# Loads, paces and a tail rearranged in a two-stage attention kernel on one core

## The chip, the cores and the metric

One of the cores of one Trainium2 chip runs the whole kernel. The metric is device time in microseconds (us) of one execution; lower is better. The engines are TensorE (PE, with its weight loads as PEld), VectorE (DVE), ScalarE (ACT), GpSimd (POOL) and SyncE (SP, which here only issues DMAs). ACT and POOL issue DMAs too.

## The reference, cut to what matters

Input x is 4 batches of 2048 tokens of 256 values. It is layer-normalised, and two branches are added to x: a sparse attention and a small feed-forward part.

```
xn = layernorm(x)
q, k, v = xn @ w.T + b                    # 16 heads of 16
idx = relu((xn @ wqi.T + bqi) @ (xn[:A] @ wki.T + bki).T)   # A = 1920
top = top_k(idx, 64)                      # 64 keys of the first 1920 per token
scores = q . k[top] * 0.25, and q . k[last 128] with a mask
out = softmax(scores) @ [v[top], v[last 128]]
x + out @ wo.T + bo + ffn(xn)
```

## The kernel before, in words

The tokens are cut into 16 chunks of 512. Each stage is one block: every engine has its own written-out instruction stream, and the streams meet through semaphores. Nothing plans the order at run time; it is the order in which each engine's function issues.

**Stage one** (`phase_one`) loads and transposes the weights, then handles the 16 chunks in the order 3, 0, 1, 2, 4, ... (`STAGE_ONE`). Per chunk PE transposes the normalised x (L864), projects it (L870 the hidden layer's input, L878 q and k, L887 v, L894 index), takes norms (L903) and does the feed-forward part (L912, L920). ACT drains with L640 to L677, DVE with L773 to L804 and takes the next chunk's moments (L725 to L732) and normalises it (L740). POOL splits the rest of q and k into bf16 parts (L598, L600). q and k are stored as three bf16 parts, values and the residual as f32, all in HBM. From the third chunk on, work of stage two's first chunk is done beside it (`EARLY_SLOTS`): window maxima (L271, L286) and the first index selections.

The setup ahead of the first chunk: SP issues the four weights, the two index weights, then x of the first chunk, then small tables (L499 to L509). ACT issues 14 more table loads (L610 to L621). POOL makes the identity (L570, L572), presets `v_out` (L574) and presets rows 96 to 98 of `keys` for two groups of heads (`ones_rows`, L239). PE waits for all of `w_loaded`, transposes weights (L826, L829) and spreads three bias rows (L830 to L832) into seven PSUM banks. DVE waits for all tables too, builds `w2_diag` (L706), waits for PE once (`setup_pe`), copies seven banks out (L711 to L715), and only then reads x (L725); ACT's square root (L629) follows, then L737 and L740.

**Stage two** (`phase_two`) takes the chunks in order. A chunk has 64 steps: four groups of four heads (a quad) times 16 key tiles. Per step PE writes the mask into scores (L1217, for the first 15 key tiles), adds queries times keys (L1309), and weighs the values of the step before (L1260); ACT takes the exponentials (L1096). DVE does top-64 selection for tiles of later chunks (L345, L347, L353), one operation per step. `SLOTS` gives single steps of a chunk a further job in the PSUM bank `misc`: "norm" (transpose one quad's output, L1225; DVE divides, L1111 and L1113), "turn" (transpose back, L1231; DVE copies, L1121), "proj" (output projection of half a chunk, L1240; DVE adds the residual, L1128), all three for the chunk before, and "window" (L271, L286) and "shift" for the chunk after. The window jobs start at step 16 of a chunk, and the first of them waits for the next chunk's queries (`q_loaded`). After the last chunk a tail runs the same norm (4), turn (2) and proj (2) jobs one after another in `misc`, and SP stores 512 rows.

At the start of stage two the quads 0 and 1 of `keys` and `v_sb` are there; POOL presets (L239) and loads quads 2 and 3 (L248 six key loads, L256 thirteen value loads each). In batch 0 these loads are issued back to back; in the batches 1 to 3 `load_keys` and `load_values` get a count in `before`, and POOL waits for each key load, and for each of four groups of value loads, to land ahead of the next. SP's loads of the next chunk's queries (L307) wait in that way in every chunk:

```
for n, (dst, src) in enumerate(stacked(...)):
    if before is not None and n > 0:
        queue.wait_ge(loaded, before + 16 * n)
    queue.dma_start(dst, src).then_inc(loaded, 16)
```

Of the kernel before, what the change touches and what calls it, by code (L numbers as in the profile page):

```python
# [10 lines left out]
P = 128  # L11

TOKENS = BATCH * SEQ
CHUNK = 512
# [96 lines left out]
SLOTS = misc_jobs()  # L111
JOBS = []
for chunk in range(CHUNKS):
    wanted = [s for s in sorted(SLOTS) if needed(chunk, *SLOTS[s])]
    JOBS.append({s: (n, *SLOTS[s]) for n, s in enumerate(wanted)})

# [268 lines left out]
def phase_one(nc, select, x_rows, wq, bq, wk, bk, wv, bv, wo, bo, wqi, bqi, wki, bki, Win, bin_, W1, b1, W2, b2,  # L385
# [18 lines left out]
    with ExitStack() as ctx:  # L404
# [53 lines left out]
        over = sb("over", [1, 1])  # L458
        bank = [ctx.enter_context(nc.psum_tensor(f"bank{i}", [P, CHUNK], f32)) for i in range(RING)]

        w_loaded, ffn_loaded = sem("w_loaded"), sem("ffn_loaded")
        x_loaded = [sem(f"x_loaded{u}") for u in range(2)]
# [8 lines left out]
        TABLES, FFN_TABLES = 20, 6  # L471
# [25 lines left out]
        def _(sp):  # L497
            for i, w in enumerate((wq, wk, wv, wo)):
                sp.dma_start(w_nat[:, i], w.rearrange("(t p) c -> p t c", p=P)).then_inc(w_loaded, 16)  # L499
            sp.dma_start(wi_nat[0:INDEX_DIM], wqi).then_inc(w_loaded, 16)  # L500
            sp.dma_start(wi_nat[INDEX_DIM:P], wki).then_inc(w_loaded, 16)
            sp.dma_start(x_in[:, 0], x_rows[bass.ds(STAGE_ONE[0] * CHUNK, CHUNK)].rearrange("(t p) d -> p t d", p=P)).then_inc(x_loaded[0], 16)
            for i, b in enumerate((bv, bo, bout)):
                sp.dma_start(rows[:, i], b.rearrange("(o n) -> o n", o=1)).then_inc(w_loaded, 16)
# [64 lines left out]
        def _(pool):  # L569
# [5 lines left out]
            pool.wait_ge(ident_ready, 3)  # L575
            for q in range(QUADS // 2):
                pool.wait_ge(select.ones_ready, q) if q > 0 else None
                select.ones_rows(q)
            pool.wait_ge(select.ones_ready, QUADS // 2)
            pool.wait_ge(setup_dve, 2)  # L580
            def block_of(k, m, u):
# [12 lines left out]
                for i in range(2):  # L594
                    for c in range(CC):
# [5 lines left out]
                                                ALU.subtract).then_inc(third_part, 1)  # L601

# [4 lines left out]
        def _(act):  # L607

            for i in range(2):
                act.dma_start(win[:, :, i], Win.rearrange("(t p) m -> p t m", p=P)).then_inc(w_loaded, 16)  # L610
                half = slice(i * FFN_M, (i + 1) * FFN_M)
                act.dma_start(wout[half], Wout).then_inc(w_loaded, 16)
# [3 lines left out]
            for i in range(2):  # L616
                half = slice(i * FFN_M, (i + 1) * FFN_M)
                js = slice(i * PAIRS_J, (i + 1) * PAIRS_J)
# [65 lines left out]
        def _(dve):  # L684
# [20 lines left out]
            for j in range(PAIRS_J):  # L705
                nc.vector.tensor_scalar(w2_diag[:, j], ident2[:], w2_c[:, j:j + 1], None, ALU.mult)  # L706
# [662 lines left out]
```

## Time and profile before

| | |
|---|---|
| runs | 3039.1, 3046.05, 3046.14 us; median 3046.05 |
| profiled execution | 3044.01 us, its span 3041.8 us |
| busy | PE 96%, DVE 89%, ACT 77%, POOL 11% of the span |
| stage one | first chunk starts on PE at 28.57, last PE work of it at 449.71 |
| stage two | first PE work at 456.15 |
| last chunk | its last value matmuls start at 3019.50; the tail ends with the store issued at 3038.57 |

Times inside the profile count from the start of the span. A row of the timeline gives start, duration, engine, source line, operation, output and input, count, and in brackets the idle time ahead of it and what ended it. Adjacent instructions of one kind are merged in a row. The rows behind the argument come further down.

### The profile page before, as it was taken

Reading aid. Unit: us, or ns where it says so; the run is one execution under the profiler, and the core shown is the slowest. Engines: PE = TensorE matmul, PEld = TensorE weight load, DVE = VectorE, ACT = ScalarE, POOL = GpSimd, SP = SyncE. Lnnn points to the kernel's source line nnn. Section 1 sums busy time; section 2 is a strip of 40 time slices with the busy share of each in tenths; the row PEclk is TensorE's granted clock in tenths of the full one; section 3 lists DMA queues with packets and bytes.
Section 4 is the critical chain, followed back from the end, with each engine's and each line's share of the span. In section 5 each row is a group of like instructions: output and inputs, shape, how many; then the busy total and the mean of one; then the engine's idle time right before and its main releaser. Section 6 shows DMA issues by size and latency. Waiting matters only on the chain.

```text
span 3041.8 us, 102307 instructions
## 1 busy us (share of the span) xinstructions
PE 2924.4 (96%) x47064; PEld 1080.2 (36%) x47064; DVE 2695.1 (89%) x2541; ACT 2348.6 (77%) x2607; POOL 323.9 (11%) x453
## 2 busy tenths in 40 slices
PE   6888988999999999999999999999999999999998
PEld 3444442333333333333333333333333333333332
DVE  4499967999999999999999999999999999999600
ACT  3545557888888888888888878888888888888886
POOL 3323333000000121000000220000002210000000
PEclk9999999999999999999999999999999999999999
DMA  3657446120212352211113440212123512021100
GB/s 111 159 144 179 138 150 89 16 52 17 52 29 47 73 89 39 42 24 38 38 36 63 73 84 18 45 18 52 29 56 66 90 38 46 18 42 26 23 16 9
DMA packets 284947, 180.38 MB, mean 59 GB/s; under 512 B 179315, under 2 KB 274326, under 8 KB 284502
## 3 DMA queue, kind: packets, MB, share of 16 engines
q1 hardware_dynamic: 268246, 139.97, 21.8%
q0 software_dynamic: 14368, 33.38, 5.8%
q8 instruction: 380, 6.23, 0.9%
q14 instruction: 65, 0.53, 0.1%
q10 hardware_dynamic: 1888, 0.28, 0.1%
HBM read 86.26 MB, written 55.05 MB: 46 GB/s over the span
## 4 chain that ended last, share of the span: by engine, by line
DVE 50%; PE 33%; issue 2%; ACT 0%; DVEq 0%; ACTq 0%
DVE index_scores L347 22%; DVE top L345 21%; PE scores L1309 12%; PE outs L1260 11%; PE scores L1217 4%; DVE maxima L286 4%; PE misc L1240 2%; DVE left_out L353 1%; PE scores L1204 1%; PE misc L1225 1%; PE misc L1231 1%; PE misc L271 0%; DVE normed L1113 0%; ACT probs L1096 0%; DVE shift_rest L295 0%
## 5 line engine op out<-in xcount | busy, mean ns | idle before, releaser
L1096 ACT ACTIVATE probs<-scores 128x1024 f32<-128x1024 f32 x2048 | 1980.5, 1024 | 404.2 <-PE scores L1309 402.4
L345 DVE MAX8 top<-index_scores 128x8 f32<-128x1920 f32 x512 | 1104.5, 2157 | 11.0 <-issue 0.7
L347 DVE MATCH_REPLACE8 index_scores<-top,index_scores 128x1920 f32<-128x1920 f32 x512 | 1097.0, 2143 | 0.0
L1309 PE MATMUL scores<-queries,keys 99*32 99x512 bf16 x16384 | 1074.0, 382 | 0.0
L1260 PE MATMUL outs<-probs,v_sb 128*17 128x512 f32 x8192 | 1063.1, 593 | 6.3 <-issue 4.7
L1309 PEld LDWEIGHTS scores<-queries,keys 99*32 99x32 bf16 x16384 | 350.5, 96 | 476.8 <-issue 252.6
L1217 PE MATMUL scores<-masks,exclude_diag 32*32 32x512 bf16 x15360 | 422.0, 386 | 9.8 <-issue 9.8
L1217 PEld LDWEIGHTS scores<-masks,exclude_diag 32*32 32x32 bf16 x15360 | 133.9, 88 | 557.7 <-ACT probs L1096 446.7
L1260 PEld LDWEIGHTS outs<-probs,v_sb 128*17 128x17 f32 x8192 | 216.3, 98 | 249.6 <-ACT probs L1096 31.9
L286 DVE TENSOR_REDUCE maxima<-misc 128x4 f32<-128x512 f32 x256 | 173.4, 677 | 34.7 <-PE misc L271 32.9
L271 PEld LDWEIGHTS misc<-window_keys,queries 96*32 96x32 bf16 (+1 forms) x3904 | 79.9, 95 | 199.1 <-issue 131.8
L1078 ACT ACTIVATE index_scores<-scores 128x960 f32<-128x960 f32 x116 | 112.6, 970 | 39.9 <-PE scores L1204 39.9
L1111 DVE RECIPROCAL inverse<-misc 128x16 f32<-128x16 f32 x64 | 15.7, 245 | 131.8 <-PE misc L1225 131.8
L271 PE MATMUL misc<-window_keys,queries 96*32 96x128 bf16 (+1 forms) x3904 | 102.3, 219 | 28.7 <-DVE maxima L286 23.2
L1204 PE MATMUL scores<-index_k,index_q 64*128 64x480 f32 x464 | 124.8, 615 | 0.0
L232 POOL DMA_DIRECT2D index_k<-index_qk x8 | 4.2, 527 | 1073.8 <-PE scores L1204 1065.7
L878 PE MATMUL bank<-xnT,wT 128*128 128x512 f32 x256 | 118.2, 605 | 0.0
L256 POOL DMA_DIRECT2D v_sb<-values x182 | 96.2, 537 | 140.2 <-DMA v_sb<-values 85.6
L248 POOL DMA_DIRECT2D keys<-k_parts x84 | 44.3, 529 | 534.0 <-DMA keys<-k_parts 275.8
L662 ACT ACTIVATE keys<-sT,b_c,w_c 128x512 f32<-128x512 f32 x128 | 97.4, 819 | 0.0
L353 DVE TENSOR_SCALAR left_out<-index_scores 128x1920 bf16<-128x1920 f32 x64 | 74.2, 1159 | 2.1
L600 POOL TENSOR_TENSOR parts<-keys,parts 128x512 bf16<-128x512 f32 x64 | 74.1, 1158 | 5.1
(104 smaller groups left out, 1329.1 us busy)
## 6 DMA issues: line engine op xcount, KB each, us to landing
queries<-q_parts SPq DMA_DIRECT2D x96, 256.0 KB, 4.2
keys<-k_parts POOLq DMA_DIRECT2D x84, 256.0 KB, 4.7
q_parts<-parts SPq DMA_DIRECT2D x32, 384.0 KB, 3.3
k_parts<-parts SPq DMA_DIRECT2D x32, 384.0 KB, 2.8
keys<-in_L_attn_x_dram SPq DMA_DIRECT2D x18, 512.0 KB, 3.9
values<-v_out SPq DMA_DIRECT2D x16, 544.0 KB, 5.1
residual<-res SPq DMA_DIRECT2D x16, 512.0 KB, 3.2
y<-residual SPq DMA_DIRECT2D x16, 512.0 KB, 4.6
```

The source lines that it names most:

```text
L271: mm = self.nc.tensor.matmul(self.misc[c:c + width, j * WINDOW:(j + 1) * WINDOW], queries[0:STACK, 4 * q + j, t * P + c:t * P + c + width] ...
L286: self.nc.vector.reduce_max(self.maxima[:, t, 4 * q:4 * q + 4], self.misc[:, :].rearrange("p (h w) -> p h w", h=4), mybir.AxisListType.X). ...
L345: self.nc.vector.max(self.top8[:, :], self.index_scores[p][:, :]).then_inc(self.topk_step, 1)
L347: self.nc.vector.match_replace(self.index_scores[p][:, :], self.top8[:, :], self.index_scores[p][:, :], -1.0)\
L353: self.nc.vector.tensor_scalar(self.left_out[:, :], self.index_scores[p][:, :], 0.0, None, mybir.AluOpType.is_ge)\
L878: mm = nc.tensor.matmul(out_bank(f"{name}{o}")[:, :], wT[:, i, c, o * P:(o + 1) * P], xnT[:, c], start=c == 0, stop=c == CC - 1)
L1078: nc.scalar.activation(select.index_scores[p][:, :].rearrange("p (a c) -> p a c", a=2)[:, :, i * PIECE:(i + 1) * PIECE], scores[:, buf * 2 ...
L1096: nc.scalar.activation(probs[s % 2][:, 2 * h:2 * h + 2], scores[:, buf * 2 * CHUNK:(buf + 1) * 2 * CHUNK] .rearrange("p (a s) -> p a s", a ...
L1204: mm = nc.tensor.matmul(score_bank(turn, half)[:, 0:PIECE], select.index_q[p][rows, :], select.index_k[rows, i * PIECE:(i + 1) * PIECE], s ...
L1217: nc.tensor.matmul(score_bank(turns_before(n, s) + j // 2, j % 2)[to, :], exclude_diag[at, at], masks[u][at, tile, :], start=True, stop=False)
L1260: mm = nc.tensor.matmul(outs[32 * j:32 * j + V_COLS, :], v_sb[:, q, j, kt * V_COLS:(kt + 1) * V_COLS], probs[s % 2][:, j], start=kt == 0, ...
L1309: mm = nc.tensor.matmul(score_bank(turn, j)[c * BLOCK:(c + 1) * BLOCK, :], keys[0:ROWS, head, at:at + BLOCK], queries[u][0:ROWS, head, :], ...
```

## The change

- **Setup.** SP issues x of the first chunk ahead of the weights. The weights get a semaphore of their own (`nat_loaded`), the three bias rows another (`rows_loaded`). PE waits for the weights only, and signals after every bank. DVE takes the moments of x and normalises it first, then copies each bank out as it comes. ACT issues 6 tables, does the square root, and then issues the 8 others (`wout`, `w1`, `b1`, `w2`, two halves each). `w2_diag` is made after the second signal to PE, and PE waits for it (a third) only at the first L912.
- **Preset of `keys`.** The two `ones_rows` of POOL move from the setup to the ends of the first two chunks of stage one, behind their last L600.
- **Stage two's first loads.** The key and value loads of quads 2 and 3 in batch 0 get `before=0`.
- **Last chunk.** Norm jobs of its quads 0, 1 and 2 run inside it, at steps 18, 34 and 50, and one turn at step 36. The tail is one norm, one turn and two projs, of which the second goes to the bank `scores` and doesn't wait for the first to be drained. The last store is split into two of 256 rows.
- A flag is computed in one instruction less.

```diff
+LAST_SLOTS = {KEY_TILES + 2: ("last_norm", 0), 2 * KEY_TILES + 2: ("last_norm", 1), 2 * KEY_TILES + 4: ("last_turn", 1),
+              3 * KEY_TILES + 2: ("last_norm", 2)}
...
+            sp.dma_start(x_in[:, 0], x_rows[...]).then_inc(x_loaded[0], 16)
             for i, w in enumerate((wq, wk, wv, wo)):
-                sp.dma_start(w_nat[:, i], ...).then_inc(w_loaded, 16)
+                sp.dma_start(w_nat[:, i], ...).then_inc(nat_loaded, 16)
...
-            pool.wait_ge(ident_ready, 3)
-            for q in range(QUADS // 2):
-                pool.wait_ge(select.ones_ready, q) if q > 0 else None
-                select.ones_rows(q)
-            pool.wait_ge(select.ones_ready, QUADS // 2)
...
+                if k < QUADS // 2:
+                    pool.wait_ge(third_part, 4 * k + 4)
+                    select.ones_rows(k)
+                    pool.wait_ge(select.ones_ready, k + 1)
...
+            act.wait_ge(norm_step, 3)
+            nc.scalar.activation(std[:, :], var_eps[:, :], ACT.Sqrt).then_inc(std_ready, 1)
+            for i, half in enumerate(halves):
+                act.dma_start(wout[half], Wout).then_inc(w_loaded, 16)
+                act.dma_start(w1_c[half], W1[:, js[i]]).then_inc(ffn_loaded, 16)
+                act.dma_start(b1_c[half], b1[:, js[i]]).then_inc(ffn_loaded, 16)
+                act.dma_start(w2_c[half], W2[:, js[i]]).then_inc(ffn_loaded, 16)
...
             take_moments(0, 0, 1)
+            dve.wait_ge(ident_ready, 2)
...
             normalise(0, 0)
+            for i in range(4):
+                dve.wait_ge(setup_pe, i + 1)
...
+            dve.wait_ge(w_loaded, 16 * TABLES)
+            nc.vector.tensor_scalar(bq_c[:], bq_raw[:], SCALE, None, ALU.mult)
+            dve.wait_ge(setup_pe, 7)
+            step(nc.vector.tensor_copy(bo_b[:], bank[6][:, 0:DIM]))
...
-                select.load_keys(pool, k_parts, 0, q, keys_loaded[q])
-                select.load_values(pool, 0, q, keys_loaded[q])
+                select.load_keys(pool, k_parts, 0, q, keys_loaded[q], 0)
+                select.load_values(pool, 0, q, keys_loaded[q], 0)
...
             last = jobs_before(CHUNKS)
-            for q in range(QUADS):
-                fill_norm(last + q, CHUNKS, q)
-            for c in range(CC):
-                fill_turn(last + QUADS + c, c)
-            for half in range(2):
-                fill_proj(last + QUADS + CC + half, half)
+            fill_norm(last, CHUNKS, QUADS - 1)
+            fill_turn(last + 1, 0)
+            fill_proj(last + 2, 0, misc, last_normedT)
+            pe.wait_ge(exps_done, SCORE_BUFS + turns_before(CHUNKS, 0))
+            fill_proj(last + 2, 1, scores, last_normedT)
```

## Rows read from the trace of the kernel before

**Rows 1.** The chain of waits: shares of the span by engine.

```profile
DVE 50%; PE 33%; issue 2%; ACT 0%; DVEq 0%; ACTq 0%
```

**Rows 2.** Stretches: length, busy time (instructions) per engine, clock, DMA share, GB/s.

```profile
640.00:2880.00 2240.00, 2214.17 (x40116) 777.23 (x40104) 2181.24 (x1826) 1853.41 (x1950) 133.28 (x252) 1.00 0.24 45
2880.00:3020.00 140.00, 139.22 (x2464) 45.13 (x2448) 4.13 (x8) 119.47 (x126) 0.00 (x0) 1.00 0.03 10
```

**Rows 3.** Timeline of the setup: start, duration, instruction, count, idle before it.

```profile
2.48 7.11 POOL L239 MEMSET keys<- 3x4096 f32 x2
2.54 3.54 DVE L698 CAST ident_b<-ident 128x128 bf16<-128x128 f32 x1 [1.47 <-POOL v_out L574]
8.60 0.62 ACTq L621 DMA_DIRECT2D w_c<-in_L_ffn_W_dram  x1
11.95 3.65 PE L826 MATMUL bank<-ident,keys 128*128 128x128 f32 x16 [11.95 <-DMA b_c<-in_L_ffn_b_dram]
13.10 1.39 DVE L706 TENSOR_SCALAR w_diag<-ident,w_c 128x64 f32<-128x64 f32 x8 [3.48 <-DMA w_c<-in_L_ffn_W_dram]
18.91 1.89 DVE L711 TENSOR_SCALAR wT<-bank 128x512 f32<-128x512 f32 x3 [4.35 <-PE bank L832]
22.82 1.41 DVE L725 BATCH_NORM_STATS2 stats<-keys 128x6 f32<-128x256 f32 x4 [0.43 <-DVE bo_b L715]
25.34 1.28 ACT L629 ACT_TABLE_LOAD   x1 [25.34 <-DVE var_eps L732]
26.87 0.18 DVE L737 RECIPROCAL rstd<-std 128x4 f32<-128x4 f32 x1 [1.63 <-ACT std L629]
28.57 1.94 PE L864 MATMUL bank<-ident,xn 128*128 128x128 f32 x8 [9.69 <-DVE xn L740]
```

**Rows 4.** The loads' rate, as a stretch of the setup.

```profile
2.00:9.00 7.00, 0.00 (x0) 0.00 (x0) 6.43 (x5) 0.00 (x0) 6.88 (x3) 1.00 1.01 279
```

**Rows 5.** PE's timeline: where the second and third chunk of stage one begin.

```profile
54.77 1.04 PE L864 MATMUL bank<-ident,xn 128*128 128x128 f32 x8
77.10 1.04 PE L864 MATMUL bank<-ident,xn 128*128 128x128 f32 x8
```

**Rows 6.** The chain of waits in stage two's first steps.

```profile
472.95 4.70 issue
487.16 2.99 issue
...
508.80 0.25 PE misc L271 x16
```

**Rows 7.** Who waited for whom, 454 to 510: total, times, longest.

```profile
DVE maxima L286 <- PE misc L271: 17.0, 1, 17.0
```

**Rows 8.** Key loads of POOL, KB and median landing: 465 to 495, then 1080 to 1160.

```profile
keys<-k_parts POOLq DMA_DIRECT2D x6, 256.0 KB, 15.3
...
keys<-k_parts POOLq DMA_DIRECT2D x11, 256.0 KB, 4.7
```

**Rows 9.** POOL's timeline: the paced loads of one quad in batch 1.

```profile
1122.43 0.52 POOL L248 DMA_DIRECT2D keys<-k_parts  x1
1166.50 2.09 POOL L256 DMA_DIRECT2D v_sb<-values  x4 [2.58 <-DMA v_sb<-values]
```

**Rows 10.** A norm job and a proj job inside the last chunk, in the chain.

```profile
2876.92 0.59 PE misc L1225 x4
2904.08 1.73 PE misc L1240 x32
```

**Rows 11.** Timeline of the tail.

```profile
3020.48 0.66 PE L1225 MATMUL misc<-ident,heads_out 128*128 128x128 f32 x4
3029.69 3.64 PE L1240 MATMUL misc<-woT,heads_out 128*32 128x256 f32 x32 [0.79 <-DVE heads_out L1121]
3037.85 0.69 DVE L1128 TENSOR_TENSOR y<-misc,y 128x512 f32<-128x512 f32 x1 [3.76 <-PE misc L1240]
```

**Rows 12.** A stretch of the tail: granted clock third from the end.

```profile
3027.00:3028.00 1.00, 0.21 (x2) 0.22 (x2) 0.69 (x1) 0.00 (x0) 0.00 (x0) 0.70 0.00 0
```

More of the change, by code:

```diff
@@ L111 @@
 SLOTS = misc_jobs()
+LAST_SLOTS = {KEY_TILES + 2: ("last_norm", 0), 2 * KEY_TILES + 2: ("last_norm", 1), 2 * KEY_TILES + 4: ("last_turn", 1),
+              3 * KEY_TILES + 2: ("last_norm", 2)}
 JOBS = []
 for chunk in range(CHUNKS):
-    wanted = [s for s in sorted(SLOTS) if needed(chunk, *SLOTS[s])]
-    JOBS.append({s: (n, *SLOTS[s]) for n, s in enumerate(wanted)})
+    slots = {s: job for s, job in SLOTS.items() if needed(chunk, *job)}
+    if chunk == CHUNKS - 1:
+        slots.update(LAST_SLOTS)
+    JOBS.append({s: (n, *slots[s]) for n, s in enumerate(sorted(slots))})
 def job_position(chunk, kind, arg):
@@ L607, in _ @@
         def _(act):
-            for i in range(2):
+            halves = [slice(i * FFN_M, (i + 1) * FFN_M) for i in range(2)]
+            js = [slice(i * PAIRS_J, (i + 1) * PAIRS_J) for i in range(2)]
+            for i, half in enumerate(halves):
                 act.dma_start(win[:, :, i], Win.rearrange("(t p) m -> p t m", p=P)).then_inc(w_loaded, 16)
-                half = slice(i * FFN_M, (i + 1) * FFN_M)
-                act.dma_start(wout[half], Wout).then_inc(w_loaded, 16)
                 act.dma_start(bin_c[half], bin_.rearrange("(p o) -> p o", o=1)).then_inc(w_loaded, 16)
@@ L814, in _ @@
             step(nc.vector.reduce_max(bound_max[:], bound[:], AX.X))
-            step(nc.vector.tensor_scalar(over[:], bound_max[:], (SPREAD_LIMIT / 2) ** 2, None, ALU.is_gt))
-            step(nc.vector.tensor_copy(flag[:], over[:]))
+            step(nc.vector.tensor_scalar(flag[:], bound_max[:], (SPREAD_LIMIT / 2) ** 2, None, ALU.is_gt))
         @block.tensor
@@ L1181, in _ @@
             last = jobs_before(CHUNKS)
-            for q in range(QUADS):
-                drain_norm(last + q, QUADS * (CHUNKS - 1) + q, q)
-            for c in range(CC):
-                drain_turn(last + QUADS + c, c)
-            for c in range(2):
-                drain_proj(last + QUADS + CC + c, CHUNKS, c)
+            drain_norm(last, QUADS * CHUNKS - 1, QUADS - 1)
+            drain_turn(last + 1, last_normedT[:, 0])
+            drain_proj(last + 2, CHUNKS, 0)
+            drain_proj(last + 3, CHUNKS, 1, scores)
         @block.tensor
@@ L1232, in fill_turn, with fill_proj @@
                 tr.then_inc(misc_filled, 1)
-            def fill_proj(count, half):
+            def fill_proj(count, half, to=misc, turned=normedT):
                 pe.wait_ge(misc_drained, count)
```

120 lines of the change are left out of this document (63 added, 57 removed).

## The prediction

> **What bounds the kernel now.** I read the chain of waits first. It says 50% DVE and 33% PE [rows 1], so two engines share the span, and the question is where each of them sets the pace. The stretches answer it [rows 2]: from 640 to 2880 DVE is busy for 2181 of 2240 us and has next to no wait, so the long stage goes at DVE's selection; from 2880 to 3020 DVE has 4 us of work and PE has 139 of 140 us, so the last chunk goes at PE. Its 64 steps start at about 2.2 us each. Three places remain where neither engine is full: the setup, the first steps of stage two, and the tail. The change works on these three. Whatever ends earlier at one of them moves all that follows, since every later start hangs on semaphores and not on a time of day.
>
> **Setup.** In the timeline of the setup [rows 3] one thing follows another: PE starts on the weights at 11.95, when the last table has landed; DVE starts to drain at 18.91, when all seven banks are filled; x is touched at 22.82 and PE starts the first chunk at 28.57. x was asked for with the weights and had landed long before.
>
> After the change, worked out in the old span's time:
> - x goes first. Loads ran at 279 KB per us in 2 to 9 [rows 4]. x has 524 KB: 1.9 us at that rate from about 2, so it lands near 4.5.
> - Moments took 22.82 to 25.34, the table load and square root to 26.87, reciprocal and normalising to 28.57 [rows 3]: 2.5, 1.55 and 1.7 us. So the square root is done near 8.5 and xn near 10.2.
> - PE now waits for x and weights, 524 + 1180 KB, with 131 KB of ACT's queue beside: 1835/279 = 6.6 us from 2, so 8.8 with the landing.
> - PE's setup took 11.95 to 18.91, 7.0 us [rows 3]: now to 15.8. The drains were 7 in 18.91 to 22.39, 0.5 us each; six of them now lie beside PE's work and one behind it: 0.5 us, and 0.1 for the handover. PE starts the first chunk at 16.4, against 28.57: **12.2 us**.
> - The late tables. ACT issues 8 loads behind the square root, 0.62 us each [rows 3]. The last one of before was issued at 8.60 and used at 13.10, 4.5 us later [rows 3]. `wout`, the fifth, is issued at 11.0 and lands by 15.5, just ahead of the 15.8 at which DVE wants it. The eighth is issued at 12.8 and lands by 17.3; ACT drains its first bank after four of the eight transposes, 1.0 us at their 1.94 [rows 3], at 17.4. Both are hidden by a hair: I take nothing, and 2 us as the bound. `w2_diag`, 1.4 us on DVE, lies beside PE's projections; without that cover it would cost its 1.4.
> - The page DMA: Bandwidth & Descriptors of the Trainium skill (its part on the two cost components of a DMA) gives a fixed cost of about 2.0 us and adds the bytes. By that, as an estimate, the eighth table lands at 15.4 and the tables could not hold anything up, and the sum stays as it is; by the row they are within 0.3 us of doing so. The row had the second x load beside it, so I count the row as the upper bound.
> - PE's clock. The first chunk took 28.57 to 54.77, 26.2 us, the second 22.3 [rows 5], and the first eight transposes 1.94 against 1.04 us [rows 3, 5], which is the 1.2 GHz level against 2.4. The setup's work of PE and its first chunk had 9.7 us of idle between them; now they have under 1 us. Some of the 3.9 us comes back. Bounds 0 and 3.9, and I take **2.5**, nearer the upper since the idle goes nearly whole.
> - The preset of `keys`, 3.55 us each [rows 3], goes to the ends of chunks one and two on POOL, behind its last L600; POOL's next work there waits for a residual store that ends later, so POOL loses nothing. But DVE's CAST that met this preset took 3.54 us [rows 3]. DVE's normalising L740 will meet it and end some 2.4 us later; behind it wait the second value drain, the norms and the residual add, which have 2 us of slack before PE's last product. What is left delays the residual store, and behind that on SP stand the first queries' loads of chunk three. Cost 0 to 1, I take **0.5**.
>
> Setup: 12.2 + 2.5 − 0.5 = **14.2 us**; bounds 9 (no clock, tables 2 late, preset 1) and 17 (weights 1 us sooner, whole clock).
>
> **First steps of stage two.** The chain has two pauses of PE that no engine ended, 4.70 at 472.95 and 2.99 at 487.16 [rows 6]. They lie where POOL's back-to-back loads of quads 2 and 3 fill the DMA engines: a key load of 256 KB takes 15.3 us to land there and 4.7 where the same loads are paced [rows 8]. The same PE code runs beside the paced loads of batches 1 to 3 without a pause in the chain. So I take it that PE's own instruction loads stand in the queues behind them. Two or three steps behind each pause run at the lower clock; I put that at 2 us a pause, an estimate from a step of 2.2 us [rows 2] of which most doubles for one step. So PE can be at step 16's window job 7.7 + 4 us, and with rounding 12 us, earlier than 508.80 [rows 6], at 496.7. DVE sat and waited 17.0 us for exactly this job, until 509.08 [rows 7], so it had been ready at 492.1; nothing else stands ahead of it. It resumes at 496.9, and from there on it is the bound: **12.2 us**. Two bounds: 8 (the pauses alone), 17 (DVE ready at 492.1).
>
> What is late next: the job also wants the next chunk's queries, six paced loads. At some 5.2 us each (the 4.7 of [rows 8] and the issue) from about 455 they are there at 486, ahead of 492. And quad 2 and 3 land later. A paced quad takes from 1122.43 to 1168.6 to issue [rows 9], 46 us, and 2.5 to land. POOL's preset ahead of them starts with the stage, so the loads start near 457.5; quad 2 is there at 506, and after its preset of 3.5 quad 3 at 556. They are wanted at steps 32 and 48, not before 456 + 48 x 2.2 = 562 [rows 2].
>
> **Last chunk and tail.** Three norms and one turn move into the chunk that goes at PE. A norm there adds 0.59 us to the chain [rows 10]: 4 x 0.59 = 2.4 lost. DVE is idle there, its part is free.
> In the tail the first norm began at 3020.48 on quad 0, which ACT had long saved [rows 11]; now it must wait until quad 3 is saved, which I put 0.8 us later, at 3021.3. From 3020.48 to 3029.69 there were four norms and two turns, 1.5 us each [rows 11]; one norm and one turn bring the first projection to 3024.3. Before, it began at 3029.69 and took 3.64, twice the 1.73 of the same job in the chunk [rows 10, 11]; the granted clock fell in the slice 3027 to 3028 [rows 12], after 7 us in which PE was half idle. The new projections begin 3 us ahead of that and run back to back, so I take 1.9 each, ended at 3028.1, and the last DVE add at 3028.9 against 3038.54: 9.6 us. Were both at the lower clock, they would end at 3031.6 and the gain be 6.2. The last store has half the rows, 262 KB less: 0.9 us at 279 KB per us [rows 4]. Together 9.6 + 0.9 − 2.4 = **8.1 us**; bounds 4.7 and 8.5. The flag's missing instruction lies beside the last residual store: nothing.
>
> **The sum.** 14.2 + 12.2 + 8.1 = 34.5 us off the profiled execution, 3044.0 (span 3041.8 and 2.2 around it): 3009.5. The median of the runs shown is 2 us above that execution, and the lowest run 5 below it, so the profiled one is a fair middle. I forecast **3010**. Differences under 0.3%, 9 us, can't be told from no change here.
>
> **The rivals.**
> - *The pauses stay.* What speaks for it: a pause is called "issue", which names no cause. Against it: those pauses sit in the two stretches with full DMA engines, and nowhere from 640 on. Gain 14.2 + 8.1 = 22.3: **3022**. The page Runtime: NRT & Kernel Launch of the Trainium skill (Instruction fetch mechanics) has instructions fetched ahead by the sequencer's own DMA queue with the cost mostly hidden, a stall coming with a taken branch. By that these straight-line pauses would be no fetches, and this rival would hold. Chance 0.12.
> - *The setup gives half.* Weights behind x land later than the mean rate says, or the late tables hold ACT's first drain; a wait for a table takes the place of the wait for all tables. At 5 us late and no clock gain: 34.5 − 7.5 = 27: **3017**. Chance 0.12.
> - *Slower: quad 3 late.* If a paced load lands not after 4.7 but near the 15.3 us of the crowded stretch [rows 8], a quad's ten paced steps take 153 us, and quads 2 and 3 are there at 611 and 767, the second 200 us behind its step. PE, and with it DVE, would wait: **3180**. It decides from the point where quad 3 is later than 562 + 34 = 596, which is 6.9 us a step against 4.6 in [rows 9]. What speaks for it is only that the queries' loads run beside the first 30 us, as they do in batch 1. Chance 0.04.
> - *As forecast*, all three at their terms: 0.72.
>
> **How the numbers follow.** The likeliest case spans from all upper bounds, 3044 − 17 − 17 − 8 = 3002, to about 3020 with two terms at their lower ends. The range is 3001 to 3023: it takes in the first two rivals. Faster by more than 9 us in all but the slow rival and a remnant: 0.93; within 9: 0.03; slower 0.04.
>
> **What would show it.** PE's first L864 of stage one at 16 to 17; its second at about 39.5. No "issue" pause over 1 us in the first 16 steps of stage two, DVE's wait for the first window job near 5 us, and a key load of POOL in that stretch landing in 5 us. Quads 2 and 3 loaded ahead of steps 32 and 48. In the tail one norm, one turn, and projections of 1.9 us at clock 1.00; from the start of the last value matmuls to the end of the last add 9.4 us, where it was 19.0. The prediction is wrong if a pause stands there in spite of short landings, if the first chunk waits for `w_loaded`, or if DVE after the first window job shows waits of its own, for then the gain of its earlier start is given back.

## The result, and the profile after

| | before | after |
|---|---|---|
| median, four runs each | 3043.44 us (3039.1 to 3046.14) | 3012.97 us (3010.48 to 3013.57) |
| profiled execution, and its span | 3044.01, 3041.8 | 3013.22, 3011.3 |

The ratio after to before is 0.9904, with a 95% interval of 0.9892 to 0.9915: about 1% faster. The forecast was 3010, so the time came within 3 us of it. Of the 34.5 us forecast for the profiled execution 30.8 came, 30.5 of them inside the span. In a later comparison the same two kernels gave a ratio of 0.9924, 3017.40 against 3041.02 us, a gain of 23.6 us only. The terms behind the total didn't all hold either, and the page alone doesn't tell it. The page of the kernel after, its busy time:

```profile
PE 2914.7 (97%) x47064; PEld 1076.2 (36%) x47064; DVE 2698.5 (90%) x2540; ACT 2349.5 (78%) x2607; POOL 325.7 (11%) x453
DVE 50%; PE 33%; issue 2%; ACT 0%; DVEq 0%; ACTq 0%
```

The second line is its chain of waits: the shares of [rows 1] again. They hardly move when 30 of 3040 us go. The timeline of the setup after, as in [rows 3]:

```profile
0.75 0.44 SPq L503 DMA_DIRECT2D keys<-in_L_attn_x_dram  x1
5.20 1.40 DVE L704 BATCH_NORM_STATS2 stats<-keys 128x6 f32<-128x256 f32 x4 [4.13 <-DMA keys<-in_L_attn_x_dram]
9.92 3.65 PE L831 MATMUL bank<-ident,keys 128*128 128x128 f32 x16 [9.92 <-DMA wi_nat<-in_L_attn_wki_dram]
15.80 1.05 PE L841 MATMUL bank<-rows,ones 1*128 1x256 f32 x2
16.89 0.42 DVE L743 COPY bo_b<-bank 128x256 f32<-128x256 f32 x1 [1.21 <-PE bank L841]
17.77 1.94 PE L874 MATMUL bank<-ident,xn 128*128 128x128 f32 x8 [0.92 <-DVEq L748]
43.77 1.04 PE L874 MATMUL bank<-ident,xn 128*128 128x128 f32 x8
59.83 5.34 DVE L719 TENSOR_SCALAR xn<-keys,mean_var,rstd 128x256 f32<-128x256 f32 x4
60.85 3.54 POOL L244 MEMSET keys<- 3x4096 f32 x1
66.10 1.04 PE L874 MATMUL bank<-ident,xn 128*128 128x128 f32 x8
68.44 0.60 SPq L560 DMA_DIRECT2D residual<-res  x1
98.17 1.04 PE L874 MATMUL bank<-ident,xn 128*128 128x128 f32 x8
```

Three things are to be seen. The first chunk starts at 17.77 instead of 28.57. It takes 26.00 us to the second chunk's start at 43.77, where before it took 26.20 [rows 3, 5]: the lower clock's cost is still there. And the normalising of the third chunk took 5.34 us beside POOL's preset, after which that chunk took 32.07 us (66.10 to 98.17), against 31.16 before.

At the start of stage two the waits of 430 to 500 have, where [rows 6, 7] had two pauses and 17.0 us:

```profile
POOL keys L253 <- DMA keys<-k_parts: 23.6, 5, 4.9
PE scores L1234 <- issue: 6.0, 1, 6.0
DVE maxima L291 <- PE misc L276: 5.0, 1, 5.0
```

Columns are total, times, longest. The 6.0 is the start of the stage, which is there before and after; no other "issue" wait of PE is left. POOL waits for each key load, at most 4.9 us. The tail, which answers to [rows 11], and the slices of a microsecond that answer to [rows 12]:

```profile
2998.19 1.05 PE L1277 MATMUL outs<-probs,v_sb 128*17 128x512 f32 x8 [0.78 <-ACT probs L1111]
3000.05 0.63 PE L1242 MATMUL misc<-ident,heads_out 128*128 128x128 f32 x4 [0.81 <-ACT heads_out L1084]
3001.48 0.66 PE L1248 MATMUL misc<-ident,normed 128*128 128x128 f32 x4 [0.81 <-DVE normed L1128]
3002.93 3.40 PE L1257 MATMUL misc<-woT,heads_out 128*32 128x256 f32 x32 [0.78 <-DVE heads_out L1136]
3006.15 1.90 PE L1257 MATMUL scores<-woT,heads_out 128*32 128x256 f32 x32
3008.13 0.69 DVE L1143 TENSOR_TENSOR y<-scores,y 128x512 f32<-128x512 f32 x1 [1.03 <-PE scores L1257]
```
```profile
3001.00:3002.00 1.00, 0.52 (x4) 0.42 (x4) 0.42 (x1) 0.00 (x0) 0.00 (x0) 1.00 0.00 0
3003.00:3004.00 1.00, 1.00 (x12) 0.52 (x16) 0.00 (x0) 0.00 (x0) 0.00 (x0) 0.50 0.00 0
3006.00:3007.00 1.00, 1.00 (x24) 0.54 (x20) 0.59 (x1) 0.00 (x0) 0.00 (x0) 1.00 0.00 0
```

One norm and one turn are left. The first projection ran at a granted clock of 0.50, the 1.2 GHz level, and took 3.40; the second ran at 1.00 and took 1.90.

**The account** between the two profiled executions, from the start of PE's or DVE's instructions named:

| place | before | after | gain, us | forecast |
|---|---|---|---|---|
| first chunk starts | 28.57 | 17.77 | 10.8 | 12.2 |
| its length (clock) | 26.20 | 26.00 | 0.2 | 2.5 |
| third chunk (preset) | 31.16 | 32.07 | −0.9 | −0.5 |
| eighth chunk, a fall of the clock in before alone | 30.04 | 28.40 | 1.6 | none |
| all up to PE's first work of stage two | 456.15 | 444.43 | 11.7 | 14.2 |
| from there to the first window job on DVE | 52.93 | 40.99 | 11.9 | 12.2 |
| from there to the last value matmuls | 2510.42 | 2512.77 | −2.35 | −2.4 |
| from there to the last add's end | 19.04 | 10.63 | 8.4 | 9.6 |
| store and end | 3.26 | 2.48 | 0.8 | 0.9 |

The last five rows add up to the 30.5 us of the spans. (The text recorded for `setup_only` calls the eighth chunk the ninth; it is the one that starts at 216.76 in the kernel before.)

This is one pair of executions, and in stage one it flatters the change. The kernel before of this pair was the slowest of the three traces with the old setup: PE's first work of stage two is at 451.81, 453.24 and 456.15 in them, 453.7 on average. In the eight traces with the new one (x first, no other change in the setup, preset at the chunks' ends or behind them) it is between 441.50 and 449.35, 445.6 on average. By these means stage one gained 8.2 us, not 11.7.

### The profile page after: what moved, and what is told of

Read it like the earlier page. It is cut to its first block, busy times and chain, and to the rows that moved or that the text cites. A ratio compares the mean times of both kernels' runs of the same rounds, so it can differ in the third digit from the quotient of the medians.

```text
span 3011.3 us, 102310 instructions
## 1 busy us (share of the span) xinstructions
PE 2914.7 (97%) x47064; PEld 1076.2 (36%) x47064; DVE 2698.5 (90%) x2540; ACT 2349.5 (78%) x2607; POOL 325.7 (11%) x453
## 4 chain that ended last, share of the span: by engine, by line
DVE 50%; PE 33%; issue 2%; ACT 0%; DVEq 0%; ACTq 0%
DVE index_scores L352 22%; DVE top L350 21%; PE scores L1326 12%; PE outs L1277 11%; PE scores L1234 4%; DVE maxima L291 4%; PE misc L1257 2%; DVE left_out L358 1%; PE scores L1221 1%; PE misc L1242 1%; PE misc L1248 1%; PE misc L276 0%; ACT probs L1111 0%; DVE normed L1128 0%; DVE shift_rest L300 0%
## 5 line engine op out<-in xcount | busy, mean ns | idle before, releaser
L600 POOL TENSOR_TENSOR parts<-keys,parts 128x512 bf16<-128x512 f32 x64 | 74.2, 1159 | 5.1
```

## The experiments

Eleven further kernels ran, and the changed one once more. Times are of the profiled execution where nothing else is said; `flood`, `flood_long`, `sp_unpaced`, `preset_late`, `warm_start`, `x_behind` and `warm_tail` ran once each. A difference of a few microseconds between single runs proves nothing here, since PE's clock falls by chance at several places of stage one, at a cost of 1 to 4.6 us (the fifteenth chunk took 34.38 us in `warm_start` and 29.82 in the changed kernel, with the granted clock at 0.50 from 386 to 394 in the former). So each experiment is read at its own place in the trace.

**One part alone.** `setup_only`, `pace_only` and `tail_only` are the kernel before with one of the three parts. The pace part is the smallest:

```
-                select.load_keys(pool, k_parts, 0, q, keys_loaded[q])
-                select.load_values(pool, 0, q, keys_loaded[q])
+                select.load_keys(pool, k_parts, 0, q, keys_loaded[q], 0)
+                select.load_values(pool, 0, q, keys_loaded[q], 0)
```

> The kernel before with the new setup and the moved preset alone; tail and loads of stage two as before. If the three parts are independent, PE's first transposes of stage one start at 17.8 as in the changed kernel (28.57 before), the third chunk of stage one is about 0.9 us longer than before, and the gain is 10 to 12 us: a span near 3031. The 1.65 us that the changed kernel won in the ninth chunk should be there only by chance, because in the trace of before it is a stretch at the lower clock. Rival: the parts lean on each other (the earlier start changes what meets in stage two), then the gain is under 7 or over 14.

> The kernel before with the paced loads of quads 2 and 3 alone. If PE's two pauses come from those loads filling the DMA engines, both are gone, DVE's wait for the first window job falls from 17.0 to 5.0 us, and the gain is 12 us: a span near 3030. Rival: the pauses depend on where the instruction stream stands, and pacing only coincided with a shifted start; then a pause of 3 to 5 us stays and the gain is under 8.

> The kernel before with the last chunk's jobs and the new tail alone. Parts independent: from the start of the last value matmuls to the end of the last add 10.6 us (19.0 before), 2.4 us more inside the chunk, 0.8 us from the half-size store: a gain of 6.8 us, span near 3035. The granted clock falls before the first projection, which takes 3.4 us, and the second takes 1.9. Rival: the fall of the clock is a matter of chance, then the first projection takes 1.9 and the gain is 8.3.

| kernel | median, runs | ratio to before (3040.75, 20 runs) | first chunk starts | third chunk | PE's pauses | DVE's wait | tail |
|---|---|---|---|---|---|---|---|
| setup_only | 3032.33, 10 | 0.9975 (0.9965 to 0.9985) | 16.25 | 34.01 | 4.90, 3.60 | 17.9 | 17.58 |
| pace_only | 3027.07, 5 | 0.9962 (0.9948 to 0.9976) | 28.14 | 30.67 | none | 4.9 | 17.59 |
| tail_only | 3031.28, 10 | 0.9973 (0.9963 to 0.9983) | 27.39 | 30.67 | 4.41, 3.23 | 17.0 | 9.16 |

The gains are 0.25, 0.38 and 0.27%, together 0.90% against the 0.96% of the whole: within the intervals the parts add. The pauses go with the pacing and with nothing else. Alone, the setup and the tail are worth 8 to 10 us by their medians, about the 9 us below which the prediction saw no difference; the intervals, from ten runs each, do tell them from nothing. The setup's 8.4 us are fewer than the 10 to 12 that were expected of it, and its third chunk is 3 us longer than before and not 0.9. In `tail_only` the rival came: the first projection took 1.93 us.

**What makes the pauses.** The prediction took full DMA engines as the cause. `flood` keeps the pacing and fills the engines with something else: eight unread copies inside HBM, 512 KB each, issued by SP ahead of the second chunk's queries.

```
+                    if n == 0:
+                        for i in range(8):
+                            sp.dma_start(junk[i], k_parts[i % 3, :, i * 1024:(i + 1) * 1024]).then_inc(junk_stored, 16)
```

> The changed kernel with eight extra copies of 512 KB from HBM to HBM, issued back to back by SP at the start of stage two, ahead of the next queries; POOL's loads stay paced. The copies are extra work that nothing reads. Theory: whatever fills the DMA engines holds up PE's instruction loads, so a pause of PE of 2 us or more that no engine ended is back within the 40 us after the start of stage two, and DVE's first window job is later than 11.9 us ahead. Rival: the pauses belonged to POOL's software-made loads, to the start of the stage or to a branch; then no pause over 1 us, and only the queries land later.

It took 3017.66, and PE had no pause over 1 us behind the stage's start that the profile calls "issue"; it waited 3.9 us for the queries. `flood_long` is the same with 24 copies:

> The changed kernel with 24 instead of 8 extra HBM copies of 512 KB back to back at the start of stage two, some 45 us of full DMA engines; extra work that nothing reads. The 8 copies gave no pause, in about 15 us of full engines; the first pause of the kernel before came 17 us after its loads began. Theory, fullness for long enough is what counts: pauses of 3 us and more appear from 17 us on. Rival, the kind of load counts and not the fullness: no pause over 1 us in 45 us of full engines.

It took 3049.24, since PE waited 29.9 us for the queries behind the copies; but still no "issue" pause over 1 us. The rival came both times. The stretch 455 to 485 of `flood_long` (PE, PEld, DVE, ACT and POOL busy, granted clock, DMA share, GB/s):

```profile
455.00:485.00 30.00, 30.00 (x532) 9.54 (x532) 29.55 (x22) 26.15 (x28) 2.77 (x4) 1.00 1.03 315
```

So full engines alone don't stop PE. The other kernel of this group, `sp_unpaced`, leaves the engines to the same loads as before but takes POOL out of it: SP issues the 38 key and value loads of quads 2 and 3 back to back, with semaphores of their own.

```
         def _(sp):
+            for q in range(QUADS // 2, QUADS):
+                select.load_keys(sp, k_parts, 0, q, first_loaded[q - 2])
+                select.load_values(sp, 0, q, first_loaded[q - 2])
...
-                select.load_keys(pool, k_parts, 0, q, keys_loaded[q], 0)
-                select.load_values(pool, 0, q, keys_loaded[q], 0)
```

> The changed kernel with the first key and value loads of quads 2 and 3 issued back to back by SP, ahead of the next queries, in place of POOL's paced ones; the same 38 loads, the same bytes. Theory A, a deep row of these particular loads (many small scattered pieces) delays PE's instruction loads whoever issues them: one or two pauses of 3 to 5 us that no engine ended are back in the first 40 us of stage two. Theory B, it takes POOL's software-made descriptors: no pause over 1 us; the queries land late, so the first window job may still wait.

It took 3032.75, and two pauses were back: theory A came. Its timeline of PE, and its stretch 450 to 480:

```profile
461.66 0.96 PE L1328 MATMUL scores<-queries,keys 99*32 99x512 bf16 x5 [2.81 <-issue]
474.44 1.04 PE L1279 MATMUL outs<-probs,v_sb 128*17 128x512 f32 x5 [3.17 <-issue]
```
```profile
450.00:480.00 30.00, 24.02 (x320) 6.36 (x316) 29.55 (x22) 15.62 (x16) 3.92 (x2) 0.80 1.08 138
```

The share is 1.08 where the copies had 1.03, but the bytes are 138 GB/s where the copies had 315. The pauses come with the key and value loads issued back to back, whoever issues them. Neither the number of pieces nor their size does it alone, as the packets in three stretches of 30 us show (all, and those under 512 B and under 2 KB): `flood_long` in 455 to 485, `sp_unpaced` and then the changed kernel in 450 to 480.

```profile
DMA packets 4643, 9.45 MB, mean 315 GB/s; under 512 B 315, under 2 KB 315, under 8 KB 4638
DMA packets 3634, 4.13 MB, mean 138 GB/s; under 512 B 1746, under 2 KB 2951, under 8 KB 3631
DMA packets 3728, 3.09 MB, mean 103 GB/s; under 512 B 2144, under 2 KB 3404, under 8 KB 3724
```

The copies have the most packets, and the changed kernel, which never pauses, has the most small ones. There the DMA share is 0.69 and a key load lands in 5.0 us; in `sp_unpaced` the loads queue up and one lands in 15.5 us. What the pausing kernels have, and neither of the other two, is a queue of small pieces.

A pause cuts a run of equal matmuls: 11 of 16 are done, then 2.81 us of nothing, then the other 5. Nothing in the kernel stands between the eleventh and the twelfth.

The trace also shows what moved on the queue that carries instructions. It is one packet of 16 KB (0.02 MB) at a time. In a window of 0.1 us that holds its start, its share of 16 engines gives its length: 111.6% of 1.6 us is 1.79 us. The windows 458.1 to 458.2 of `sp_unpaced` and 474.6 to 474.7 of the kernel before, and then 461.5 to 461.6 of the kernel after:

```profile
q8 instruction: 1, 0.02, 111.6%
```
```profile
q8 instruction: 1, 0.02, 79.2%
```
```profile
q8 instruction: 1, 0.02, 97.9%
```

| kernel | packet starts, length | ends | PE goes on |
|---|---|---|---|
| before | 474.6, 1.27 | 475.9 | 477.64 |
| before | 486.8, 1.60 | 488.4 | 490.15 |
| sp_unpaced | 458.1, 1.79 | 459.9 | 461.66 |
| sp_unpaced | 470.9, 1.79 | 472.7 | 474.44 |
| setup_only | 464.5, 1.30 | 465.8 | 467.57 |
| setup_only | 477.2, 1.63 | 478.8 | 480.62 |
| tail_only | 469.9, 1.25 | 471.2 | 473.08 |
| tail_only | 482.8, 1.51 | 484.3 | 485.85 |

In all eight pauses PE goes on 1.5 to 1.9 us after a packet of instructions has ended, and that packet started during the pause or at most 0.8 us ahead of it. In the kernel after such packets start at 454.1, 461.5 and 468.2, some 7 us apart, and PE never stands; in `pace_only` they start 5.1 to 10.8 us apart (454.7 to 486.2), without a pause either. In the kernel before the two starts 457.9 and 474.6 are 16.7 apart, and the second starts of the other pausing kernels come 12.7 to 12.9 us behind the first. The packets are not much longer (1.25 to 1.79 against 1.27 to 1.72 us), they start late. So all eight pauses fit the step of the prediction that PE's own instruction loads stand behind these loads, with a narrower condition than it gave. That is the timing; whether a packet is PE's, and what asks for it, isn't in the trace. Which property of the queued pieces holds a packet back (their size, their addresses, or that they go to SBUF where the copies stayed in HBM) was not tried.

The Trainium skill, Runtime: NRT & Kernel Launch (Instruction fetch mechanics), has the sequencer fetch blocks of 16 KiB by a DMA queue of its own, with the cost mostly hidden and a stall where a branch is taken. The packets of 16 KB agree with it. "Mostly hidden" holds beside the paced loads and beside the copies; in straight-line code beside the unpaced loads the pauses were 2.81 to 4.90 us each, and if they are late fetches, as their timing says, the measurement decides there.

**The preset.** In `preset_late` POOL starts the preset only behind the next chunk's normalising.

```
                     pool.wait_ge(third_part, 4 * k + 4)
+                    pool.wait_ge(xn_ready, k + 2)
                     select.ones_rows(k)
```

> The changed kernel with each of POOL's two presets of keys waiting until DVE has normalised the next chunk. If DVE's L719 was held up by the preset (5.3 us for four against 2.1 before), it takes 2.1 again in the second chunk, the residual store of the second chunk goes out 1.4 us earlier, and the third chunk of stage one takes 30.7 to 31.2 us instead of 32.1 or more. Rival: the third chunk is held by the queries' loads in any case and keeps its 32 us.

It took 3014.36. Its timeline, DVE, POOL and SP:

```profile
57.53 2.08 DVE L720 TENSOR_SCALAR xn<-keys,mean_var,rstd 128x256 f32<-128x256 f32 x4
59.73 3.51 POOL L244 MEMSET keys<- 3x4096 f32 x1 [1.24 <-DVE xn L720]
64.72 0.36 SPq L560 DMA_DIRECT2D residual<-res  x1
```

The normalising is back at 2.08 us from 5.34, so DVE did stand still while POOL wrote the preset. The residual store goes out 0.92 us after the third chunk's start at 63.80, where it was 2.34 after it in the changed kernel. The Trainium skill, SBUF — State Buffer (SBUF: two separate sides), has DVE and GpSimd share a pair of ports as an exclusive lock held for a whole instruction, where DVE works in a mode that takes both ports. The 5.34 beside a preset of 3.54, and the 2.08 without it, agree.

The third chunk nevertheless took 31.93 us, hardly less than 32.07: the rival came. What sets its length is a wait of PE ahead of the first window product, in the kernel before, the kernel after and `preset_late`:

```profile
96.73 0.58 PE L271 MATMUL misc<-window_keys,queries 96*128 96x128 bf16 x4 [5.55 <-issue]
87.41 0.59 PE L276 MATMUL misc<-window_keys,queries 96*128 96x128 bf16 x4 [7.23 <-issue]
84.81 0.58 PE L276 MATMUL misc<-window_keys,queries 96*128 96x128 bf16 x4 [6.93 <-issue]
```

The product needs the queries, six loads that SP issues behind the residual store. The profile says "issue" here too, but the time fits the queries. The last of the six was issued at 81.9, 72.9 and 68.2 in these kernels, and the slowest took 14.7, 14.4 and 16.5 us to land: 96.6, 87.3 and 84.7, and PE goes on 0.1 us later. That holds, to 0.2 us, in all fourteen traces. In `preset_late` the loads were issued earlier, counted from the chunk's start, and landed more slowly; why is not settled.

**The clock at the start.** `warm_start` puts five unread products, 512 columns wide, ahead of PE's setup. They change no output.

```
+            for i in range(5):
+                nc.tensor.matmul(bank[i % 5][:, :], ident[:], v_out[:, :, :, :].rearrange("p h t v -> p (h t v)")[:, 0:CHUNK],
+                                 start=True, stop=True)
             pe.wait_ge(nat_loaded, 16 * NAT_TABLES)
```

> The changed kernel with five matmuls of 128x512 f32 on PE ahead of the weight transposes; their output is overwritten and never read. In the runs so far the setup's 7 us of small transposes never brought the clock up; it rose about 8.6 us after the first chunk's start, some 6 us after its 512-wide products began. Theory: the wide matmuls bring it up, so the setup's PE work takes under 7 us and the first chunk 22.5 to 24 instead of 25.3 to 26.0, 2 to 5 us in all. Rival: the level is lost again during the small transposes, and nothing is won.

It took 3014.18, but at its place it did half of what it should:

```profile
9.83 1.97 PE L834 MATMUL bank<-ident,keys 128*128 128x128 f32 x16 [0.80 <-DMA wi_nat<-in_L_attn_wki_dram]
14.53 1.06 PE L877 MATMUL bank<-ident,xn 128*128 128x128 f32 x8 [1.03 <-DVEq L748]
16.42 3.48 PE L883 MATMUL bank<-xnT,win 128*128 128x512 f32 x4 [0.82 <-ACT xnT L643]
```

The 16 transposes took 1.97 instead of 3.65, and the first chunk began at 14.53 and took 24.14 us, which `sp_unpaced` and `warm_tail` undercut with 23.84 without the fill. The projection at 16.42 took 3.48 for four, near the 3.78 of the changed kernel: the clock was up for the transposes and had fallen again behind them. The second chunk began at 38.67, 2.8 us ahead of the mean of the eight kernels without the fill (40.53 to 43.77). The gain is gone from the total; stage two began at 445.75, later than in the changed kernel, since the fifteenth chunk alone lost 4.6 us to a fall of the clock.

What the expectation says of the runs so far, that the setup's small work never brought the clock up, is not what the traces say, and this matters more than the fill. It did in `tail_only`, `setup_only` and `flood`, which ran before; in all, in one of the three traces with the old setup (`tail_only`) and in seven of the nine with the new one and no fill; the changed kernel's profiled execution and `x_behind` are the other two of the nine. The timeline of `after_again`, the same kernel as the changed one, and a stretch of it:

```profile
14.15 0.59 PE L841 MATMUL bank<-rows,ones 1*128 1x256 f32 x2
15.66 1.73 PE L874 MATMUL bank<-ident,xn 128*128 128x128 f32 x8 [0.92 <-DVEq L748]
18.07 3.78 PE L880 MATMUL bank<-xnT,win 128*128 128x512 f32 x4 [0.69 <-ACT xnT L643]
18.00:20.00 2.00, 1.93 (x3) 0.89 (x4) 1.19 (x8) 0.02 (x1) 0.00 (x0) 0.50 0.29 50
```

The single-row products took 0.59 us here where they took 1.05 in the changed kernel's profiled execution. Then the clock fell again: the granted clock is 0.50 in 18 to 20, and the first four projections took 3.78.

**x behind the weights.** `x_behind` issues x as the last of the first group of loads.

> The changed kernel with x of the first chunk loaded behind the weights, as in the kernel before, and all else as changed. x lands near 9.5 instead of 5.1, so xn is ready near 14 and DVE drains all the banks behind it: the first chunk starts 2 to 3 us later, near 19, although PE's transposes start up to 1.7 us sooner. Rival: x's place is worth nothing, since PE's setup work ends at 15 to 17 anyway and hides it; then the start stays within 1 us.

It took 3013.67. PE began on the weights at 8.43, 1.5 us sooner, but the normalising ended only at 14.6 and the first chunk started at 18.50, against 16.5 as the mean of the kernels with x first (15.66 to 17.77). PE stood 3.14 us there, for DVE. So in this one run x belongs first, by 2 us against the mean; its price is that the weights land later.

**The tail's clock.** `warm_tail` puts 7, 5 and 5 unread transposes between the tail's jobs.

> The changed kernel with 17 unread transposes on PE in the idle stretches of the tail: 7 ahead of the norm, 5 ahead of the turn, 5 ahead of the projections. Theory: the clock falls there because PE is half idle, so with the idle filled both projections take 1.9 us, and from the last value matmuls' start to the last add's end it is 9.1 us (10.6 in the changed kernel, 9.2 where the clock happened to stay). Rival: the clock falls all the same, and it stays near 10.6.

It took 3011.95, with projections of 1.93 and 1.91 and a tail of 9.16 us. `after_again` is the changed kernel itself on the same chip:

> The changed kernel unaltered, beside the others on the same chip. Expected: 3010 to 3014, a ratio to the kernel before of 0.990. First chunk at 16.2 to 17.8, third chunk 32 to 34 us.

It too had 1.93 and 1.91, and a tail of 9.17, without the fill; its median was 3017.4 over six runs (3010.09 to 3020.94), ratio 0.9924 (0.9912 to 0.9936). That is above the 3010 to 3014 that were expected, and the first chunk's start at 15.66 and the third chunk's 31.22 us lie below their ranges. Over the nine executions with the new tail and no fill the tail took 9.16 or 9.17 five times, and 10.55 to 10.82 in the other four, in which the clock fell ahead of the first projection. The fill was there in two executions, both 9.16. That doesn't show that it helps.

**All of it.** `combined` takes four wide products at the start, loads the bias rows and spreads them first, counts `wout` with the tables that come late, makes both presets behind the first chunk's normalising, and fills the tail.

```
+                if k == 0:
+                    pool.wait_ge(third_part, 4)
+                    pool.wait_ge(xn_ready, 2)
+                    for q in range(QUADS // 2):
+                        select.ones_rows(q)
+                        pool.wait_ge(select.ones_ready, q + 1)
```

> The changed kernel with what the runs so far point to: four wide matmuls on PE ahead of the setup (unread output), the bias rows loaded and spread before the weights, the late wout counted with the tables that the feed-forward part waits for, both presets of keys at the end of the first chunk behind DVE's normalising, and unread transposes on PE between the tail's steps. Worked out: setup 1.9 us of PE instead of 3.7 and no rows behind it, so the first chunk starts near 13.3 (16.2 to 17.8 now), and is 1 to 1.5 us shorter; third chunk 1 to 2 us shorter; tail 1 us on average. Together 5 to 7 us below the changed kernel, 3005 to 3008. Rival: chance falls of the clock in stage one, 1 to 2 us each, cover it, and the difference is under 3 us.

The median of five runs was 3013.07 (3007.93 to 3015.99), ratio 0.9902 (0.9888 to 0.9917) beside the 0.9924 of `after_again` in the same comparison. The intervals overlap, so it is not shown to be faster than the changed kernel, and it did not come to the 3005 to 3008 expected. Its third chunk took 30.79 us (PE's wait ahead of the first window product is 5.34), but its setup lost what the fill should have won:

```profile
9.62 0.59 PE L836 MATMUL bank<-rows,ones 1*128 1x256 f32 x2
11.96 3.68 PE L841 MATMUL bank<-ident,keys 128*128 128x128 f32 x16 [1.75 <-DMA wi_nat<-in_L_attn_wki_dram]
17.23 1.94 PE L879 MATMUL bank<-ident,xn 128*128 128x128 f32 x8 [1.17 <-DVEq L750]
```

The three small loads of bias rows went ahead of the weights, and the weights landed at 11.96 instead of 9.92. PE stood 1.75 us, and the clock was down again.

## Why the prediction was right, and where a step of it failed

**First steps of stage two: right in size and, as far as shown, in mechanism.** DVE waited 5.0 us for the first window job where "near 5" was forecast, and 11.9 us came where 12.2 was the term. The pauses are 7.7 of it; the other 4.2 are the slow steps behind them, for which 4 was estimated: in the kernel before, the granted clock is 0.50 in 478 to 480 and in 492 to 494, and in the kernel after it is 1.00 from 450 on. `pace_only` shows the gain alone (0.38%, 11.6 us), `sp_unpaced` takes it away again, with 19.8 us of DVE's wait (PE's 3.2 us for the queries, which SP issued behind those loads, are within it). "Full DMA engines" as the condition was too wide, as `flood_long` shows; that loads of instructions are what is late fits the times of all eight pauses, and no more. Key loads landed in 5.0 us in 450 to 480, and quads 2 and 3 were loaded ahead of their steps, so the slow rival had no ground. The rival "the pauses stay" is refuted by the trace and not only by the time.

**The first chunk's start: the mechanism right, 1.4 us too large.** PE's setup began at 9.92, where 8.8 was worked out from the mean rate, and the handover and the last bank took 0.3 more. The late tables didn't hold anything: DVE touched `bq_raw`, behind its wait for all of `w_loaded`, at 15.52, ahead of the last bank at 16.89, and PE's first product with `w2_diag` (L912 before, L924 after) followed its predecessor at 37.50 without a wait. Over all runs, three kernels with the old setup start at 28.0 on average (27.39 to 28.57), and eight with the new one, x first and no fill, at 16.5 (15.66 to 17.77): 11.6 us. The difference is the clock: in the other seven it rose within the setup, whose work then took 5.0 to 5.9 us instead of 6.9.

**The clock term: wrong.** The step said that some of 3.9 us comes back as PE's idle time goes, and took 2.5. It was 0.2 here, and the second chunk began at 43.77 and not near 39.5 (the prediction's own terms give 40.1). Over all runs the first chunk took 25.3 on average with the old setup (24.66 to 26.20) and 25.0 with the new one (23.84 to 26.00). The idle did go, but it was not what the low clock hung on. Where the setup's work had raised the clock, as in seven of the eight, it fell again at 16 to 18 us, around the chunk's transposes, with PE standing 0.92 us ahead of them and 0.69 to 0.82 behind, and was back only at 21 to 24, in the run of 512-column products. In the changed kernel's profiled execution it had not risen in the setup and rose some 8.5 us into the chunk, as before. The granted clock reads 1.00 there all the same; ahead of its first change in a trace the durations decide (1.94 us for the eight transposes at 17.77, 1.04 at 43.77). What the clock gave back came mostly ahead of the chunk, as a shorter setup, and not in this execution.

**The preset: too small.** 0.5 was forecast and 0.9 measured; over the nine traces with the preset at the chunks' ends the third chunk took 32.8 us on average (31.22 to 34.06), against 30.8 (30.67 to 31.16) before, so the real size is nearer 2.0, beyond the step's bound of 1. The chain that was described, normalising to store to queries, is there, and the 2.0 lie at its end: PE's wait for the queries was 7.55 us on average in those nine (6.17 to 8.81) against 5.60 (5.46 to 5.78). The step took 2 us of slack off the delay ahead of the store; the store nevertheless went out 1.4 us later after the chunk's start than before. `preset_late` cures the normalising and the store, but its queries landed in up to 16.5 us and took that back; `combined`, with both presets out of that chunk, has 30.79.

**Last chunk and tail: one size off.** The jobs in the chunk cost 2.35 us where 2.4 was forecast, and the half store gave 0.8 where 0.9 was. (Over all traces, the stretch from the first window job to the last value matmuls took 2511.8 to 2514.8 us with those jobs and 2509.9 to 2510.5 without.) The add's end gave 8.4 instead of 9.6, because the first projection took 3.40 and not 1.9. The prediction said it would outrun the fall of the clock; the fall came at 3002 to 3003, sooner after the chunk's end than in [rows 12]. The nine executions show this as a matter of chance: 9.16 us where it doesn't fall, about 1.5 more where it does. The old tail varies too: 19.04 here, 17.6 in `setup_only` and `pace_only`. The three together lay inside the bounds of 4.7 and 8.5 (8.4 + 0.8 − 2.35 = 6.9).

The misses in the setup (1.4 + 2.3 + 0.4) and the tail (1.2) went one way, and 1.6 us of chance in the eighth chunk went the other. By the means over all traces the setup and stage one brought 8.2 us, as `setup_only` did by its runs (0.25%, 7.6 us), where 14.2 were forecast with 9 as the lowest bound. So the total came within 3 us with luck: the setup's term was too large by 6 us, the kernel before had medians of 3040.75 and 3041.02 us in the later comparisons and not 3044, and the changed kernel in the second of them 3017.4.

## What to carry to other kernels

Where PE stops in the middle of a run of equal matmuls and the profile names "issue", look at the instruction queue's packets and at what loads beside them; small pieces issued back to back are worth pacing if they are not needed soon. But "issue" can also be a wait for a load: compare its end with the landings. Time taken out of a start-up doesn't bring the clock with it: read from durations and from the granted clock where it rises and where it falls again, and in more than one execution. A preset on POOL beside DVE's normalising cost DVE nearly its full length here (3.26 of 3.54 us), and what waits behind it is to be charged too.

## What the runs showed of the hardware that was not expected

- PE stops for 2.8 to 4.9 us in straight-line code beside queued small loads that move only some 140 GB/s (138 in `sp_unpaced`), and not beside copies at 315 GB/s with about the same DMA share. It goes on 1.5 to 1.9 us after the end of a 16 KB packet of instructions that started late.
- The same setup work of PE raised the clock in some executions and not in others (0.59 or 1.05 us for a pair of single-row products; seven of nine with the new setup), and where it rose it fell again at the first chunk's start. Five products ahead of the setup halved the sixteen transposes (3.65 to 1.97 us) in one run.
- In the tail, too, the same code kept the clock in five of nine executions and lost it in four (9.16 against 10.55 to 10.82 us).
- Small loads ahead of large ones are not free: three rows of 256 values put ahead of the weights moved the last weight's landing from 9.92 to 11.96 us (9.76 to 10.01 in the nine kernels with x, then the weights), in one run.
